# More input and normalised buffers, and normalisation two tiles ahead, in the stage before attention

**Profile.** The page is one execution under the profiler, slowest core; times in us unless marked ns, Lnnn a source line. Parts: engine busy times, 40 slices in busy tenths (PEclk is TensorE's granted clock), DMA queues, the critical chain, the costliest instruction groups (busy, mean ns, idle before and its releaser), DMA issues.

```text
span 1447.3 us, 43388 instructions; the slowest of 8 cores (1437.5 to 1447.3 us)
## 1 busy us (share of the span) xinstructions
PE 1328.5 (92%) x17136; PEld 817.5 (56%) x17136; DVE 709.0 (49%) x1663; ACT 1047.0 (72%) x1139; POOL 419.8 (29%) x585
## 2 busy tenths in 40 slices
PE   5878999999999999999988999989999999999863
PEld 2335676666666666665555555655555555556431
DVE  0452343323232333333224667676767667667654
ACT  0355777777777777777767888878888888887541
POOL 3120111100010000000004655655556555556431
PEclk9999999999999999999999999999999999999886
DMA  9931112202020110022942122311222221122020
GB/s 146 203 119 47 36 39 67 69 15 57 15 64 24 42 44 27 24 77 57 128 109 79 54 74 75 118 61 66 75 91 67 87 75 66 62 67 89 31 74 29
DMA packets 66103, 99.40 MB, mean 69 GB/s; under 512 B 30080, under 2 KB 41728, under 8 KB 65392
## 3 DMA queue, kind: packets, MB, share of 16 engines
q1 hardware_dynamic: 56784, 82.51, 18.2%
q0 software_dynamic: 8832, 13.06, 6.4%
q10 hardware_dynamic: 288, 1.05, 0.2%
HBM read 76.56 MB, written 33.09 MB: 76 GB/s over the span
## 4 chain that ended last, share of the span: by engine, by line
PE 76%; DVE 8%; issue 5%; ACT 5%; DMA 3%; POOL 2%; DVEq 0%; ACTq 0%; POOLq 0%; SPq 0%
PE fb L372 34%; PE sc L1059 17%; PE av L1089 15%; ACT p_sb L1076 4%; PE fb L424 4%; DVE gt L877 2%; DMA wl_sb<-wl 1%; PE sc L372 1%; PE fb L834 1%; DVE x L795 1%; PE fb L759 1%; PE av L372 1%; ACT xn L270 1%; PE sc L1061 1%; PE fb L317 1%
## 5 line engine op out<-in xcount | busy, mean ns | idle before, releaser
L1076 ACT ACTIVATE p_sb<-sc 128x1024 bf16<-128x1024 f32 x1024 | 992.1, 1024 | 267.3 <-PE sc L1061 264.6
L1089 PEld LDWEIGHTS av<-v_sb,p_sb 128*128 128x128 bf16 x8192 | 321.3, 98 | 98.0 <-issue 4.1
L1059 PE MATMUL sc<-q_sb,k_sb 64*128 64x256 bf16 x2048 | 331.2, 272 | 17.9 <-ACT p_sb L1076 16.4
L1089 PE MATMUL av<-v_sb,p_sb 128*128 128x65 bf16 x8192 | 340.4, 193 | 0.5 <-ACT p_sb L1076 0.5
L1061 PE MATMUL sc<-q_sb,k_sb 64*128 64x256 bf16 x2048 | 333.4, 273 | 0.0
L1059 PEld LDWEIGHTS sc<-q_sb,k_sb 64*128 64x128 bf16 x2048 | 144.3, 94 | 86.2 <-issue 50.1
L261 POOL TENSOR_SCALAR rsa<-sta 128x1 f32<-128x1 f32 x32 | 7.2, 226 | 544.9 <-DVE sta L256 404.7
L1061 PEld LDWEIGHTS sc<-q_sb,k_sb 64*128 64x128 bf16 x2048 | 140.9, 94 | 0.0
L372 PE MATMUL fb<-bw_sb,x3fm 128*128 128x512 bf16 x488 | 139.2, 388 | 1.0 <-DVE x3fm L246 0.9
L372 PE MATMUL fb<-wo_sb,ut 128*128 128x512 bf16 x480 | 132.7, 383 | 2.9 <-DVE rT L1107 1.5
L372 PE MATMUL fb<-xfm,wq_sb 128*128 128x512 bf16 x512 | 129.5, 381 | 0.0
(11 more groups left out here) (190 smaller groups left out, 1485.1 us busy)
## 6 DMA issues: line engine op xcount, KB each, us to landing
xst<-x SPq DMA_DIRECT2D x64, 512.0 KB, 4.5
out<-y_sb SPq DMA_DIRECT2D x32, 512.0 KB, 3.1
urow<-u_scr SPq DMA_DIRECT2D x30, 256.0 KB, 4.7
u_scr<-u SPq DMA_DIRECT2D x64, 64.0 KB, 2.3
q_scr<-kq SPq DMA_DIRECT2D x32, 128.0 KB, 2.7
q_sb<-q_scr SPq DMA_DIRECT2D x4, 1024.0 KB, 7.0
u_scr<-u_sb SPq DMA_DIRECT2D x8, 512.0 KB, 3.4
wkT_sb<-wkT POOLq DMA_DIRECT2D x8, 256.0 KB, 13.0
```

What stands on the lines that cost most here:

```text
L1059: t.matmul(sc[slot][:, ci * 256:(ci + 1) * 256], k_sb[0:64, j, c * 128:(c + 1) * 128], qa[0:64], start=True, stop=True, tile_position=(0, 0))
L1076: exp_tok[g] = P.op("S", lambda a: a.activation(ps[:], sc[slot][:], AF.Exp, bias=-SHIFT, scale=1.0), tok, av_tok.get(g - 4))
L1089: r = t.matmul(av[u % 2][:, o:o + 65], ps[:, h * 512 + ci * 256 + qh * 128:h * 512 + ci * 256 + (qh + 1) * 128], v_sb[:, j, c * 130 + h * ...
```

**Timings so far.**

| what | us |
|---|---|
| median of 3 runs | 1450.06 (1449.22 to 1450.44) |
| profiled execution | 1448.89 |
| span of the slowest core, core 7 | 1447.3 |
| TensorE busy in the span | 1328.5 (92%) |
| v fold, first matmul | 48.5 |
| first exponentials of attention | about 128.5 |

**Computes.**

```python
x = L0_attn_x                                   # (16, 2048, 1024) f32
# attention, on h = layernorm(x)
q = (h @ Wq + bq)                               # 16 heads of 64
k = ((h @ Wk + bk) @ Wl + bl)
v = ((h @ Wv + bv) @ Wl + bl)
attn = softmax(q k^T / sqrt(64))
x = x + layernorm((attn @ v) @ Wo + bo)
# ffn, on h = layernorm(x): a base matrix, a shared low-rank pair,
# and 6 routed low-rank pairs of which the router picks 2 per token
x = x + layernorm(h @ base_W.T + base_b + shared + routed)
```

**Modification.** The input buffers become six and the normalised ones four while the stage before attention lasts (`state["p0"]`). The new ones lie in bytes that attention uses later: three input buffers on the second `q0_sb` and on `p_sb`, two normalised ones on `kq`. Their first later users wait for the last reader. The first six loads are issued together, and `tile0(t)` normalises tile t+2; tiles 0 and 1 are normalised during the last two groups of the k fold.

```diff
+        xst += [at("xst%d" % (3 + i), 168448 + 4096 * i, [D], F32) for i in range(3)]
+        xn += [at("xn%d" % (2 + i), 197120 + 2048 * i, [D], BF16) for i in range(2)]
...
-            slot = xload["n"] % 3
+            slot = xload["n"] % (6 if state["p0"] else 3)
...
-            ring4, xs = n % 4, n % 2
+            ring4, xs = n % 4, n % (4 if state["p0"] else 2)
+            xn_slot[n] = xs
...
-        for t in range(3):
+        for t in range(6):
             pre_x(0, t)
 
         def ln0(t):
             if t < 16:
                 ln_of[0, t] = ln_in(0, t)
-                if t + 3 < 16:
-                    pre_x(0, t + 3)
+                if t + 6 < 16:
+                    pre_x(0, t + 6)
...
         def tile0(t):
-            ln0(t + 1)
+            ln0(t + 2)
             tr_in(ln_of[0, t], t // 4, t % 4)
...
-            if i == 6:
-                ln0(0)
+            if i > 5:
+                ln0(i - 6)
...
         state["p0"] = False
+        p0_free = [xload["free"][3:6]]
+        for i in range(4):
+            kq_free[i] = xn_free[2 + i // 2]
...
-                              tok, av_tok.get(g - 4))
+                              tok, av_tok.get(g - 4) if g > 3 else p0_free)
```

More of the change, by code:

```diff
@@ L188, in build_nc @@
         qrow = [P.new("qrow%d" % i) for i in range(NCH)]
-        qx = [P.new("qx%d" % i) for i in range(3)]
+        qx = [P.new("qx%d" % i) for i in range(6)]
         qkq = [P.new("qkq%d" % i) for i in range(4)]
@@ L272, in ln_apply @@
             return P.op("G", lambda g: g.tensor_scalar(out, src, r_[:, 1:2], r_[:, 2:3], ALU.mult, ALU.add), *toks)
-        xload = {"n": 0, "free": [None] * 3}
+        xload = {"n": 0, "free": [None] * 6}
         def load_x(seq, t, *toks):
-            slot = xload["n"] % 3
+            slot = xload["n"] % (6 if state["p0"] else 3)
             xload["n"] += 1
@@ L281, in load_x @@
                                xload["free"][slot], *toks)
-        xn_free = [None, None]
+        xn_free = [None] * 4
+        xn_slot = {}
         xfm_free = [None] * 6
@@ L312, in tr_in @@
             pb = bank(b).bitcast(BF16)
-            xs = n % 2
+            xs = xn_slot[n]
             def mm(t):
@@ L341, in evict @@
                     q0_ev[mo, sl] = ev_bias("V", q0_sb[mo % 2][:, sl * SLT:(sl + 1) * SLT], pa, bcols[:, mo:mo + 1],
-                                            0.125, tok, q0_last.get(mo - 2), c_tok)
+                                            0.125, tok, p0_free if mo == 1 else q0_last.get(mo - 2), c_tok)
                     return q0_ev[mo, sl]
```

**Forecast.** TensorE was taken to bound the front, waiting for normalised tiles: 18.5 us of waits plus about 5 us of low clock, less 5 us left, a gain of 18 to 19 us, giving 1431 us (1426 to 1438).

**Effect.** The edit saved 1.2% of the run time.

The changed kernel takes 1433.37 us (median); the kernel before took 1449.9 us in the same comparison. The ratio is 0.9884, 95% interval 0.9867 to 0.9902: about 1.2% faster, 16.5 us. Some executions of either kernel run one die at a lower granted clock and take longer (one of the changed kernel took 1585.53 us); ratios, profiles and further comparisons go by the undisturbed ones. The profiled execution took 1433.54 us, with a span of 1431.9 us on core 7, the slowest core as before.

A forecast was written before the change was run, and what follows sets the result against it.

The forecast's parts named there:

- The cover: Stage before attention: two tiles normalised ahead give 4.7 us of TensorE work, covering the 4.72 us from statistics to transposes.
- The clock: Matmul groups before attention: the granted clock drops after pauses, stretching three or four groups, costing about 5 us more.
- What stays: Stage before attention: 5 us remain, some 3 us early while loads share the DMA engines, 2 us at the last tiles.
- The late load: Fourth input tile: issued at 51.47 only when a buffer came free, took 8.97 us; more input buffers remove this.
- The feared delay: Six early loads delay the v weight's second half (46.2 us) and VectorE blocks: about 1452 us; chance of slower 0.03.
- From the stage to the end: After the stage: TensorE is nearly full, so attention's earlier start carries the 18 to 19 us gain through to the end.

**Why the prediction was right.**

The main cause of the measured 16.5 us is the order of issue in front of attention. Tile t+1's statistics stood in VectorE's queue behind the eviction of the matmul group just before, and TensorE had only one set of transposes and one more group to do before it needed the normalised tile. With the normalisation issued earlier, the idle time of TensorE between the first v-fold matmul and the first score matmul fell from 19.6 to 4.8 us. With the order alone put back, all new buffers kept, it was 18.1 us and the kernel took 1450.8 us, no faster than before. The forecast gain was 18 to 19 us; the stage before attention gave 19.4 us, the whole kernel 16.5.

- **The cover.** The prediction compared the 4.72 us from a tile's statistics to its transposes with TensorE's work in between, 1.74 us of group plus 0.61 us of transposes, and said that two tiles' worth, 4.7 us, would nearly cover it. That held: waits for normalised tiles fell from 18.5 to 3.4 us. It was tested from another side: one tile ahead, but issued before the group, covers 2 x 1.74 + 0.61 = 4.09 us, and TensorE waited 5.7 us in all, with times of 1433.3 and 1435.4 us. So it is the covered time that counts, not the number of tiles. The comparison gives the direction and not the size: the uncovered 2.37 us on each of 16 tiles would be 37.9 us, and 18.5 us in ten waits were there.

- **The clock.** The prediction put about 5 us on the low clock behind the pauses. The same work had TensorE busy for 59.70 us before and for 55.09 us after: 4.6 us, and a fall of the clock remained in the changed kernel, so the total was somewhat above 5 us. The two rows are stretches of core 7 of the kernel before, ahead of and inside one of the groups that took twice as long:

```profile
60.00:65.00 5.00, 1.93 (x9) 0.69 (x7) 2.90 (x6) 1.24 (x2) 1.05 (x3) 1.00 1.07 270
65.60:69.00 3.40, 3.40 (x11) 1.00 (x8) 0.67 (x2) 0.65 (x1) 1.05 (x3) 0.52 0.61 170
```

  TensorE is busy for 1.93 of 5 us, with the clock still at 1.00. Then it works without a gap, at 0.52, close to the lower level of 1.2 GHz. The Trainium skill, page "TensorE: Matmul & The Clock Gate", section "What's actually happening", says that the clock knows these two levels only, 1.2 and 2.4 GHz, set by recent activity. The trace agrees: a group of eight matmuls takes 1.74 or about 3.4 us, a factor of about two.

  On core 7 the clock fell behind such pauses, but not every core shows it. These are cores 0 and 4 in the same execution of the kernel before, each from its first v-fold matmul to its first score matmul:

```profile
48.60:122.60 74.00, 53.95 (x488) 31.38 (x491) 36.64 (x70) 33.93 (x36) 16.86 (x48) 1.00 0.56 142
48.50:128.50 80.00, 61.19 (x494) 33.85 (x492) 36.70 (x70) 34.01 (x36) 16.85 (x48) 0.89 0.51 131
```

  Core 0 was idle for 20.05 us and its clock stayed at 1.00; core 4 was idle for 18.81 us, and the same work took TensorE 7.2 us longer. The 5 us fit core 7, the slowest core, which sets the time. What decides whether the clock falls behind a pause, no run shows.

- **What stays.** The prediction left 5 us, 3 of them early and 2 at the last tiles. 4.8 us of idle time stayed, 1.6 early and 3.2 late, and some low clock: 55.09 us busy on core 7, against 53.37 on core 3 of the same execution, whose clock stayed at 1.00. So the total was near, with a little more left than thought, and its split was not right: the early loads hurt less, and the end hurt more, with 1.0 us at the last tile of the v fold and 2.2 us among the k and q projections, where one group follows each tile.

- **The late load.** The prediction counted the fourth tile's load (8.97 us, issued when a buffer came free) as a part of the pauses. It is a small part. With three input buffers and the new order the kernel took 1436.1 us, so the order with two more normalised buffers gives 13.2 of the 16.5 us, and six input buffers about the rest; the intervals of the two ratios overlap a little. With the old order the six input buffers gave nothing, since a tile that is there early is no use while its statistics stand behind an eviction. The Trainium skill, page "Perfetto Trace Analysis", section "Optimization Strategy", says that a gap that keeps repeating can mean too few buffers for the next tile. Here such gaps were there, but doubling the buffers left 18.1 us of idle time; the place in the queue was the cause.

- **The feared delay.** Six loads at once could have held up the second half of the v weight and blocked VectorE. TensorE never waited for that weight, and VectorE waited 3.9 us for loads, against 4.9 us before. What the earlier input loads held up was a transfer that nobody needed soon. These are the landing times of the two halves of the q weight, before and after, counted from their issue at 12.3 and 13.2 us:

```profile
DMA to landing us min/median/max: 43.0/48.3/53.5
```

```profile
DMA to landing us min/median/max: 55.8/64.8/73.8
```

  The second half came at 13.2 + 73.8 = 87.0 us instead of 66.7, and its first use after the change is at 97.6 us. The input loads are the cause: on the eight cores this half landed 53.6 to 56.6 us after its issue with three input buffers and the new order, 63.4 to 66.8 us with six and the old order, and 71.4 to 73.8 us with six and the new one. The Trainium skill, page "DMA: Bandwidth & Descriptors", section "Issuing engines are not separate DMA queues", says that transfers of all issuing engines share the same 16 DMA engines and interleave. The trace agrees: input loads from SyncE pushed back a weight issued by GpSimd, with the DMA share at 1.03 to 1.07 until 82 us.

- **From the stage to the end.** 19.4 us were gained in the stage, and 15.4 us show in the profiled spans. The v fold itself began 1.9 us later in the profile after (50.39 for 48.48), behind weight loads that start before any input load (TensorE waited 2.5 us for them, 1.0 us before). This start scatters by as much within one execution: 48.5 to 50.8 us on the eight cores before, 49.0 to 51.0 after. That leaves 17.5 us at the first score matmul (127.8 to 110.3), of which 16.8 us are there at the last one (1393.3 to 1376.5). The stretch behind attention then took 55.4 us instead of 54.0. Of these 1.4 us, 0.8 are the wait at the very end for the store of the last tile, before and after:

```profile
SPq L51 <- DMA out<-y_sb: 0.3, 1, 0.3
```

```profile
SPq L51 <- DMA out<-y_sb: 1.1, 1, 1.1
```

  This wait is 0.3 to 0.4 us on all 16 cores of the two profiled executions with three input buffers, and 1.1 us on all 24 cores of the three with six, whatever the order. So it comes with the six input buffers; why, no run shows, and the rest of the difference stays open.

**What to carry to other kernels.**

When TensorE waits for a chain of short operations on other engines, compare the chain's length with the TensorE work that stands between its start and its use, and count from where the chain's first operation really sits in its engine's queue. Moving that issue ahead of an eviction that waits for TensorE can be worth as much as a whole extra tile of distance: here 1433.3 to 1435.4 us against 1450.8 us. More input buffers help only after the order lets the tiles be used.

**What the runs showed of the hardware.**

The granted clock also fell where TensorE was hardly idle. In the changed kernel it paused for 0.97 us, ran eight transposes and then 64 matmuls of one column; the rows are core 7 from the transposes on, then the group behind them:

```profile
86.30:88.50 2.20, 2.15 (x73) 2.18 (x74) 1.45 (x4) 2.17 (x3) 1.08 (x4) 0.91 0.08 23
88.50:91.80 3.30, 3.30 (x14) 1.22 (x12) 0.16 (x1) 2.95 (x3) 0.55 (x2) 0.54 0.05 5
```

The profile shows TensorE busy for 2.15 of 2.20 us and for all of the next 3.30, at a clock of 0.54, and that group of eight took 3.28 us instead of 1.74. The same pause and the same matmuls do not always bring this. On core 3 of the same execution, after a pause of 0.97 us:

```profile
86.20:88.40 2.20, 2.14 (x73) 2.17 (x74) 1.45 (x4) 2.17 (x3) 1.08 (x4) 1.00 0.03 7
88.40:90.10 1.70, 1.70 (x12) 0.75 (x10) 0.16 (x1) 1.67 (x2) 0.56 (x2) 1.00 0.00 0
```

The clock stayed at 1.00 there, as on cores 4 and 6, and on the other five it fell. So neither the pause nor the narrow matmuls decide it by themselves, and what does is open.
